# A four-layer kernel on eight cores: a row bounce moved to another queue, a conversion moved to other turns, key sums from an accumulator

## The diff under test

Five things are changed. The bounce of the gain and bias rows is issued by ScalarE's queue, in two turns (letter d), and no more by SyncE's; SyncE now waits for it only ahead of the second group of weights, and issues the adjacency and the third group of weights before the bounce of the query row. The conversion of the adjacency (c) comes later in ScalarE's turns. In some twenty places, on all engines, two waits that stand one behind the other change places. In layer 2 the key sums are taken from ScalarE's accumulator as it makes the exponentials, where VectorE reduced them, and VectorE's bias for the keys is made by two operations over both halves with a wait between them. All four strings of turns are new.

```diff
 ORDER = {
-    "act": "iipiiipaa1ai32311302c233133002213212100201i303i23203313212cc202c01313301123020203121131020103012013121220122313000300",
-    "pool": "ii1i320a01a2333a3222i1133120302012311i02301031201001332122002130",
-    "pe": "0h1230213ah12hh103hh1032haah1032a13123302132023303310322132121020121300332032032132112302012303013123010323213103213121230120101012102020132210221013300300",
-    "dve": "a023102131a1230a12013a323021032131330222310003213221303132032023213211303230121231200101310321000120120021213030",
+    "act": "ipipiidiada1a31i2i331032233i3001223122101020313c0c32203313212c20201333c011123022003111231020010312301122202231313100000",
+    "pool": "ii1320ia0ia213a3332221132310032020311i12301021001233120213002130",
+    "pe": "h012321301hah123hhh1320haah1230a131023302312032303303122312210212103130032032032132113202013023103123103230213103121231020101012102020122302213011330000",
+    "dve": "a012321310a312a10231a3232000312331310212320003231223103132032032132121303230121230120011313021002011020022131030",
 }
@@ sync @@
-            sp.wait_ge(s["p_turned"], 1)
-            sp.dma_start(kept[:, 0:2], side_rows[0:B, 0:2]).then_inc(s["p_kept"], 16)
             sp.dma_start(mask_bd[:], a["mask_bd"]).then_inc(s["ld_mask"], 16)
-            sp.wait_ge(s["p_kept"], 16)
-            spread(sp.dma_start, 0, 2, "p_rows")
             sp.dma_start(rowvec[:], a["rowvec"].rearrange("(o n) -> o n", o=1).to_broadcast([P, len(ROWVECS) * C + 1])
                          ).then_inc(s["ld_row"], 16)
+            sp.wait_ge(s["p_kept"], 16)
             sp.dma_start(w[:, slice(*WEIGHT_LOADS[1])], a["w"][:, slice(*WEIGHT_LOADS[1])]).then_inc(s["ld_w1"], 16)
...
+            sp.dma_start(label[:], a["label"]).then_inc(s["ld_label"], 16)
+            sp.dma_start(adj[:], a["adj"]).then_inc(s["ld_adj"], 16)
+            sp.dma_start(w[:, slice(*WEIGHT_LOADS[2])], a["w"][:, slice(*WEIGHT_LOADS[2])]).then_inc(s["ld_w2"], 16)
             sp.wait_ge(s["p_qrow"], 1)
             sp.dma_start(kept[:, 2:3], side_rows[0:B, 2:3]).then_inc(s["p_kept_q"], 16)
-            sp.dma_start(label[:], a["label"]).then_inc(s["ld_label"], 16)
-            sp.dma_start(adj[:], a["adj"]).then_inc(s["ld_adj"], 16)
             sp.wait_ge(s["p_kept_q"], 16)
             spread(sp.dma_start, 2, 3, "p_rows_q")
-            sp.dma_start(w[:, slice(*WEIGHT_LOADS[2])], a["w"][:, slice(*WEIGHT_LOADS[2])]).then_inc(s["ld_w2"], 16)
@@ scalar @@
+            def rows_out():
+
+                yield
+                act.wait_ge(s["p_turned"], 1)
+                act.dma_start(kept[:, 0:2], side_rows[0:B, 0:2]).then_inc(s["p_kept"], 16)
+                yield
+                act.wait_ge(s["p_kept"], 16)
+                spread(act.dma_start, 0, 2, "p_rows")
+
...
+                act.wait_ge(*done("l1_zt", n))
                 act.wait_ge(s["p_gains"], 1)
-                act.wait_ge(*done("l1_zt", n))
...
-                        i = act.activation(k2t[n][:, k, b * S:(b + 1) * S], halves(X)[:, k, b * S:(b + 1) * S], ACT.Exp, bias=kb[n][:, k, b:b + 1])
+                        i = act.activation(k2t[n][:, k, b * S:(b + 1) * S], halves(X)[:, k, b * S:(b + 1) * S], ACT.Exp, bias=kb[n][:, k, b:b + 1],
+                                           accum_out=krec[n][:, k, b:b + 1])
@@ tensor @@
...
+                pe.wait_ge(*done("l1_h", n))
                 pe.wait_ge(s["ld_w0"], 16)
-                pe.wait_ge(*done("l1_h", n))
@@ vector @@
...
-                for k in range(KC):
-                    bias = V("L2bk", k)
-                    i = dve.scalar_tensor_tensor(kb[n][:, k], kmax[n][:, k], bias, bias.to_broadcast([P, TB]), ALU.subtract, ALU.add)
-                i.then_inc(s["l2_kb", n], 1)
+                bias = bc(V("L2bk"), 2, TB)
+                dve.tensor_tensor(kmax[n][:], kmax[n][:], bias, ALU.subtract).then_inc(s["l2_kmb", n], 1)
+                dve.wait_ge(*done("l2_kmb", n))
+                dve.tensor_tensor(kb[n][:], kmax[n][:], bias, ALU.add).then_inc(s["l2_kb", n], 1)
...
                 dve.wait_ge(*done("l2_ke", n))
                 kr = krec[n][:].rearrange("p k b -> p (k b)")
-                dve.tensor_reduce(kr, k2t[n][:].rearrange("p k (b r) -> p (k b) r", b=TB), AX.X, ALU.add).then_inc(s["l2_ksum", n], 1)
-                dve.wait_ge(*done("l2_ksum", n))
                 dve.reciprocal(kr, kr).then_inc(s["l2_krec", n], 1)
```

More of the change, by code:

```diff
@@ L42 @@
 ORDER = {
-    "act": "iipiiipaa1ai32311302c233133002213212100201i303i23203313212cc202c01313301123020203121131020103012013121220122313000300",
-    "pool": "ii1i320a01a2333a3222i1133120302012311i02301031201001332122002130",
-    "pe": "0h1230213ah12hh103hh1032haah1032a13123302132023303310322132121020121300332032032132112302012303013123010323213103121230120101012102020132210221013300300",
-    "dve": "a023102131a1230a12013a323021032131330222310003213221303132032023213211303230121231200101310321000120120021213030",
+    "act": "ipipiidiada1a31i2i331032233i3001223122101020313c0c32203313212c20201333c011123022003111231020010312301122202231313100000",
+    "pool": "ii1320ia0ia213a3332221132310032020311i12301021001233120213002130",
+    "pe": "h012321301hah123hhh1320haah1230a131023302312032303303122312210212103130032032032132113202013023103123103230213103121231020101012102020122302213011330000",
+    "dve": "a012321310a312a10231a3232000312331310212320003231223103132032032132121303230121230120011313021002011020022131030",
 }
@@ L58 @@
         l1_h1 n1b_st n1b_mv l1_a l1_x2 n2_st n2_mv
-        l2_kmax l2_kb l2_qv l2_qmax l2_ksum l2_krec l2_qsum l2_qrec l2_ctxs
+        l2_kmax l2_kmb l2_kb l2_qv l2_qmax l2_krec l2_qsum l2_qrec l2_ctxs
         l2_yr n2b_st n2b_mv l2_hv l2_s0 l2_s1 l2_og l2_x3
@@ L356, in tile @@
                 yield
+                pool.wait_ge(*done("l2_krec", n))
                 pool.wait_ge(s["ld_mask"], 16)
-                pool.wait_ge(*done("l2_krec", n))
                 pool.tensor_tensor(krec_bd[n], bc(bc(mask_bd[:], 1, KC), 1, TB),
@@ L364, in tile @@
                 yield
+                pool.wait_ge(*done("l3_nz", n))
                 pool.wait_ge(s["p_rows_q"], 32)
-                pool.wait_ge(*done("l3_nz", n))
                 pool.tensor_tensor(qb[n], qself_row[:, n], nz[n][:, 0:1].to_broadcast([P, C]), ALU.mult).then_inc(s["l3_qn", n], 1)
@@ L379, in tile @@
                 yield
+                pool.wait_ge(*done("l3_o", n))
                 pool.wait_ge(*done("l3_sfb", n))
-                pool.wait_ge(*done("l3_o", n))
                 pool.tensor_tensor(att[n][:, 0], att[n][:, 0], sfb[n][:], ALU.add).then_inc(s["l3_add", n], 1)
@@ L502, in tile @@
                 yield
+                act.wait_ge(*done("l2_yt", n))
                 act.wait_ge(s["p_gains"], 2)
-                act.wait_ge(*done("l2_yt", n))
                 by_sample(h2[n], X, gain2, bias2, n, range(1)).then_inc(s["l2_h", n], 1)
@@ L543, in tile @@
                     act.activation(p3t[n][:, d], bank.rearrange("p (j r) -> p j r", r=P), ACT.Copy).then_inc(s[f"l3_pts{d}", n], 1)
-            turns("act", {"p": keys(), "i": clear(), "a": side_work(), "c": cast(),
+            turns("act", {"p": keys(), "i": clear(), "a": side_work(), "d": rows_out(), "c": cast(),
                           "0": tile(0), "1": tile(1), "2": tile(2), "3": tile(3)})
@@ L626, in tile @@
                 yield
+                pe.wait_ge(*done("p_key", n))
                 pe.wait_ge(s["ld_ident"], 16)
-                pe.wait_ge(*done("p_key", n))
                 for b in range(TB):
@@ L634, in tile @@
                 yield
+                pe.wait_ge(*done("p_gt", n))
                 pe.wait_ge(s["ones_set"], 1)
-                pe.wait_ge(*done("p_gt", n))
                 for b in range(TB):
@@ L644, in tile @@
                 yield
+                pe.wait_ge(*done("p_stat", n))
                 pe.wait_ge(s["ld_const"], 16)
-                pe.wait_ge(*done("p_stat", n))
                 for k in range(KC):
@@ L713, in tile @@
                 yield
+                pe.wait_ge(*done("l2_xn", n))
                 pe.wait_ge(s["ld_w1"], 16)
-                pe.wait_ge(*done("l2_xn", n))
                 project_t(X, "L2k", lambda k: xn[n][:, k], P).then_inc(s["l2_k", n], 1)
@@ L752, in tile @@
                 yield
+                pe.wait_ge(*done("l3_xts", n))
                 pe.wait_ge(s["ld_w2"], 16)
-                pe.wait_ge(*done("l3_xts", n))
                 project_row(X[:, 0:C], "L3s", x3t[n])
@@ L764, in tile @@
                 yield
+                pe.wait_ge(*done("l3_sft", n))
                 pe.wait_ge(*done("l3_tm", n))
-                pe.wait_ge(*done("l3_sft", n))
                 sft_b = sft[n].rearrange("p k (b r) -> p k b r", b=TB)
@@ L798, in tile @@
                     yield
+                    pe.wait_ge(*done(f"l3_p{d}", n))
                     if d == 1:
                         pe.wait_ge(*done("l3_vbd", n))
-                    pe.wait_ge(*done(f"l3_p{d}", n))
```

(26 more changed lines are left out.)

## The program it belongs to

```python
x = L0(x, r=cond, u=cond)   # channel mask: key = r ** (1/mean(x)), keep the upper half, rescale
# layer 1: norm scaled and shifted by rows made from cond, 16 heads over 64 positions
h = gamma * ln(x) + beta                      # gamma, beta = cond @ Wg.T + bg, cond @ Wb.T + bb
att = softmax(q @ k.T) / D ** 0.5
h1 = (att @ v) @ Wp.T + bp + x
x = gamma * ln(h1) + beta + h1
# layer 2: linear attention; keys are normalised over the 64 positions
q, k, v = softmax(xn @ Wq + bq, -1), softmax(xn @ Wk + bk, axis=1), xn @ Wv + bv
ctx = einsum('bnhd,bnhl->bhdl', k, v);  y = q @ ctx
x = x + cond * (silu(ln(y) * (1 + scale) + shift) @ out_W + out_b)
# layer 3: graph attention in two directions, 20 keys for each sample
self_feat = concat(x, q_exp) @ W_self.T + b_self
for d in range(2):
    A = adj (int32, 11 labels) or its transpose, 20 keys
    aff = where(A.sum(-1) > 0, q @ k.T / 4, -9e15) + (A @ w_bias + b_bias)
    output += softmax(aff) @ kv, through Wout
out = x + relu(output)
```

## Baseline

| | before |
|---|---|
| median of 3 runs | 140.24 us (139.92 to 140.99) |
| the profiled execution's own time | 139.47 us |
| its span, slowest core | 137.7 us (cores 135.1 to 137.7) |
| busy: TensorE, VectorE, ScalarE, GpSimd | 116.5, 95.8, 74.9, 49.1 us |
| granted TensorE clock, mean | 0.964 of full speed on that core |
| read from device memory | 10.33 MB |

### One profiled run, no edit

How to read it: one execution, slowest core, us unless ns; L and a number is a source line. 1 busy time by engine, 2 the same in 40 slices (tenths; PEclk the granted TensorE clock), 3 DMA queues, 4 the chain that set the end, 5 groups by cost and what they waited for, 6 DMA issues and landing times.

```text
span 137.7 us, 3422 instructions; the slowest of 8 cores (135.1 to 137.7 us)
## 1 busy us (share of the span) xinstructions
PE 116.5 (85%) x1324; PEld 98.0 (71%) x1324; DVE 95.8 (70%) x270; ACT 74.9 (54%) x192; POOL 49.1 (36%) x87
## 2 busy tenths in 40 slices
PE   0789999989921999989898898999999999999800
PEld 0787697978810787868676666897989998988700
DVE  0249889984860548979999999979954774418980
ACT  2990005557505579596774876545155419697700
POOL 1100002432060000757685677243830358206240
PEclk9999999999996589999999999999999999999995
DMA  6899219999789700000000000000000000000004
GB/s 123 179 317 313 72 34 203 268 315 249 179 177 278 313 8 0 5 0 0 0 2 5 0 2 0 0 5 0 0 5 0 0 5 2 5 0 7 0 0 152
DMA packets 4674, 11.09 MB, mean 81 GB/s; under 512 B 692, under 2 KB 3132, under 8 KB 4164
## 3 DMA queue, kind: packets, MB, share of 16 engines
q1 hardware_dynamic: 4082, 10.50, 28.2%
q10 hardware_dynamic: 576, 0.38, 1.3%
HBM read 10.33 MB, written 0.55 MB: 79 GB/s over the span
## 4 chain that ended last, share of the span: by engine, by line
PE 44%; DMA 19%; DVE 19%; ACT 6%; issue 4%; SPq 3%; ACTq 1%; DVEq 0%
DMA adj<-in_adj 14%; PE bank L554 10%; PE bank L562 6%; DMA x<-in_x 4%; PE bank L568 3%; PE bank L691 3%; PE bank L794 3%; PE bank L632 3%; DVE stats L867 3%; PE bank L759 2%; PE bank L700 2%; PE bank L684 2%; ACT vbd L532 2%; PE bank L813 2%; DVE z L948 2%
## 5 line engine op out<-in xcount | busy, mean ns | idle before, releaser
L327 POOL TENSOR_TENSOR rstd<-mv,neg_half 128x1 f32<-128x1 f32 x16 | 9.1, 570 | 27.1 <-DVE mv L869 27.1
L554 PE MATMUL bank<-orow,w 128*128 128x40 f32 (+1 forms) x128 | 15.6, 278 | 0.0
L554 PEld LDWEIGHTS bank<-orow,w 128*128 128x128 f32 x128 | 15.0, 192 | 0.5 <-issue 0.2
L554 PE MATMUL bank<-ht,w 128*128 128x128 f32 x96 | 13.8, 291 | 1.2 <-ACT ht L482 0.8
L554 PEld LDWEIGHTS bank<-ht,w 128*128 128x128 f32 x96 | 12.3, 202 | 2.6 <-issue 2.5
L562 PE MATMUL bank<-w,ht 128*128 128x256 f32 x48 | 11.8, 381 | 0.0
L684 PE MATMUL bank<-kbd,q1t 64*64 64x256 f32 x64 | 5.0, 449 | 5.7 <-ACT vbd L460 5.7
L929 DVE TENSOR_REDUCE nmax<-bank 128x16 f32<-128x1024 f32 x4 | 4.8, 1222 | 7.1 <-PE bank L684 7.1
L562 PEld LDWEIGHTS bank<-w,ht 128*128 128x128 f32 x48 | 8.5, 190 | 0.8
L343 POOL TENSOR_TENSOR x<-h,sample_rows 128x256 f32<-128x256 f32 x4 | 3.1, 770 | 15.9 <-DVE h L943 15.9
L445 ACT ACTIVATE z<-x,nmean,rstd 128x256 f32<-128x256 f32 x8 | 4.8, 603 | 7.1 <-POOL nmean L332 7.1
(11 more groups left out here) (159 smaller groups left out, 313.4 us busy)
## 6 DMA issues: line engine op xcount, KB each, us to landing
w<-in_w SPq DMA_DIRECT2D x2, 1024.0 KB, 11.9
w<-in_w SPq DMA_DIRECT2D x1, 1792.0 KB, 10.7
sample_rows<-kept SPq DMA_DIRECT2D x2, 512.0 KB, 7.0
rowvec<-in_rowvec SPq DMA_DIRECT2D x1, 896.5 KB, 9.5
adj<-in_adj SPq DMA_DIRECT2D x1, 880.0 KB
first_w<-in_first_w SPq DMA_DIRECT2D x1, 768.0 KB, 11.8
first_w<-in_first_w SPq DMA_DIRECT2D x1, 512.0 KB, 6.7
cond_row<-in_cond SPq DMA_DIRECT2D x2, 256.0 KB, 14.1
```

The lines of the kernel that those rows point to most:

```text
L327: pool.tensor_tensor(rstd[n][:], mv[n][:, 1:2], neg_half[:], ALU.pow).then_inc(s[name + "_rs", n], 1)
L554: i = pe.matmul(dst[:, mh * n:(mh + 1) * n], W(name, k, mh * P, mh * P + P), rhs(k), start=(k == 0), stop=(k == KC - 1))
```

## Measured

The kernel now needs 7.5% less time.

| | before | after |
|---|---|---|
| median | 140.12 us (139.92 to 140.99, 4 runs) | 129.90 us (129.62 to 144.53, 4 runs) |
| undisturbed runs of after | | 129.62, 129.78, 130.02 us |
| ratio | 1 | 0.9253 (95% interval 0.9201 to 0.9306) |
| profiled execution: time, span | 139.47, 137.7 us | 130.02, 128.2 us |
| busy: TensorE, VectorE, ScalarE, GpSimd | 116.5, 95.8, 74.9, 49.1 us | 112.8, 94.5, 76.0, 48.6 us |

One more execution of the changed kernel took 144.53 us with two cores of one die at a granted clock of 0.84; it is left out of the ratio, and without it the median is 129.78 us.

What follows compares the result with a forecast made beforehand. The prediction took ScalarE's order, not its load, as the limit where the change acts, with VectorE limiting from 60 to 84 us; 140.2 - 8.2 - 0.5 + 1.0 = 132.5 us, range 129.5 to 136.

Steps and rivals of the forecast that it cites:

- two terms: Ahead of layer 1's energy products: 5.7 us of TensorE idle behind ScalarE's early conversion plus 2.5 us low clock, 8.2 us.
- The clock term: TensorE after the idle time, granted clock 0.67 from 44 to 52 us: 0.9 + 1.0 + 0.6 = 2.5 us more.
- both terms come through to the end: The 8.2 us survives: TensorE sets the pace from 84 to 120 us, VectorE's stretch before it moves forward.
- the one for the new turns: Waits that the shorter first layer uncovers in the new turns: 1 us charged against the gain.
- The key sums: 60 to 84 us: VectorE loses four 0.30 us reductions, ScalarE takes sixteen accumulating activations; at most 0.5 us in favour.
- The row bounce: On ScalarE's queue it holds ScalarE for a stretch in which it waited 10.65 us anyway, so costs nothing.
- The turned waits: Waits that change places were put at hundredths of a microsecond each.

## Afterwards

### Why the prediction was right, and where its sum was off

The prediction was 132.5 us with a range of 129.5 to 136; the kernel takes 129.9 us. The main cause was named rightly, the sum was 2.6 us too high, and the measured time lies near the lower end of the range.

**The main cause is one wait in ScalarE's order.** ScalarE's turn for converting the adjacency stood ahead of a copy that layer 1's energy products need. On the slowest core it waited 5.54 us for a load that landed at 42.9 us, and TensorE stood idle 5.73 us behind it. With that one turn moved later and nothing else changed, the kernel took 132.12 us against 140.05, 7.9 us of the 10.2 us; with the turn put back early in the changed kernel it lost about 7.6 us again. The prediction's two terms for it, 5.7 us of idle time and 2.5 us of low clock, came to 8.2 us; by the ratio of that run (0.9422) the gain is 8.1 us.

**The clock term is real and was sized at the upper end of what was measured.** After the idle time the granted clock was 0.67 from 44 to 52 us, a mean of the two levels: 0.50, which is 1.2 GHz, from 44 to 48 us, and mostly the full 2.4 GHz behind that; sixteen energy products took 1.99 us, where they take 1.09 us at the full clock. With TensorE kept busy through most of the stall by 40 small products, the clock stayed at 1.00 on two cores whose loads landed at 42.77 and 42.95 us, and their spans were 135.1 and 135.3 us; cores of the kernel before with loads at 42.73 and 42.89 us had 136.9 and 137.7 us. That makes 1.6 to 2.6 us for the clock, against the 2.5 us predicted from durations at either level. The Trainium skill says in "TensorE: Matmul & The Clock Gate", section "HAM oscillation — how this bites in real kernels", that a long enough wait for data throttles the array again, so that the work behind the wait starts cold. This case agrees: the low clock followed an idle time of 5.73 us, and one of 2.96 us behind 4.54 us of small products, and did not follow those of 0.69 and 2.20 us behind the same products.

**That both terms come through to the end was right.** The prediction argued that TensorE sets the pace from 84 to 120 us and that the nearly full stretch of VectorE before it can move forward as a whole. In the kernel with that one turn moved, layer 3's first product with the labels starts at 78.25 us instead of 86.64 us, and the span is 129.9 us against 137.7.

**The step that failed is the one for the new turns.** The prediction charged 1 us, an estimate from no row, for waits that the shorter first layer would uncover in them. With all the new turns and nothing else, the kernel before took 131.20 us (ratio 0.9319), and with the later conversion alone 132.12 us (0.9422): the other turns gain 0.9 us by the medians and 1.4 us by the ratios, where a loss of 1 us was put down. This is 1.9 to 2.4 of the 2.6 us of the error. Where it shows: from 52 to 84 us TensorE is busy 28.87 us of 32 with only the conversion late, 30.02 us with all the new turns, and 30.84 us in the changed kernel; and from the last energy products of layer 1 to the first labels product of layer 3 the three take 35.6, 35.0 and 34.1 us, on every core. The prediction had read VectorE's 11.06 and 11.32 us of 12 as a limit; but from 52 to 84 us its busy time stays at 29.1 to 29.7 us in all three, while the same stretch holds more of TensorE's work. An engine that is busy nine tenths of the time still left room for another order of its work.

**The key sums** were put at no more than 0.5 us in favour, and that size holds. With them put back on VectorE the changed kernel took 130.49 us, 0.6 us more by the medians, though the intervals of the two ratios (0.9269 to 0.9359 and 0.9201 to 0.9306) overlap. The stretch from layer 1's last energy products to layer 3's first labels product shows the sign plainly: 34.57 to 34.60 us on the eight cores with the sums on VectorE, 34.13 to 34.15 us in the changed kernel. The reading behind the term was loose: one reduction takes 0.39 us, where the prediction counted 0.30, and only three of the four stood between 60 and 84 us, the fourth at 91.6 us, so that the 1.2 us of VectorE's time came out right by luck.

**The row bounce was said to cost nothing, and with the old turns that was wrong.** ScalarE did wait in that stretch, but its wait ended before the bounce did. It sends the spread of the rows first and copies the gains behind it, at 22.57 us instead of 20.50 us, and TensorE's first projection of layer 1 starts at 24.55 us instead of 23.81 us (both kernels with the old turns and a late conversion). The new turns put the first copy of the gains ahead of the spread, and there the cost is less sure: the first projection starts at 22.77 to 24.68 us on the eight cores of the changed kernel and at 23.82 to 25.36 us on those of the same kernel with the sums on VectorE, against 22.98 to 24.08 us with the new turns and the bounce on SyncE's queue. The changed kernel with only the bounce put back was not run.

**The turned waits** were put at hundredths each, and no row or run has them alone. With the old turns, the bounce, the load order, the turned waits and the key sums together make 132.06 us against 132.12 us; as layer 1 starts some 0.7 us later there, the others may give some of it back. With the new turns, the bounce, the load order and the turned waits together take 0.4 us out of the stretch from layer 1's energy products to layer 3 (34.97 to 34.99 us without them, 34.57 to 34.60 us with them). Which of them does it stays open.

### What to carry to other kernels

When an engine waits for a load, look at what stands behind that instruction in the same engine's order: here a 0.6 us conversion whose result nothing read for another 40 us held up TensorE for 5.7 us. Add to the idle time what the granted clock takes after it, from the durations of one shape at either level (here 0.9 us for sixteen products, 1.6 to 2.6 us in all). And read a busy share of nine tenths as nearly full only for the order of work at hand: a new order of the same instructions made this kernel 0.9 to 1.4 us faster.

### What was not expected of the hardware

The same load of 880 KB does not land at the same time on the eight cores. In the kernel before it was issued at 22.6 to 24.8 us and waited for until 40.2 to 42.9 us, 16.8 to 19.2 us after its issue; in the kernel with the stall filled it was waited for until 44.9 us, 20.5 us after its issue. Where an engine waits for it, the cores differ by 2.6 us in span (135.1 to 137.7 us) or, with the clock kept up on some and not on others, by 7.6 us (132.5 to 140.1 us); where none waits for it, by 1.4 us (126.8 to 128.2 us).

An accumulating activation of 128x64 shows as two rows, the activation at its old 0.3 us and a read of the accumulator of 0.21 us. The two overlap in part: four of them took 0.35 us longer together, 0.09 us for each.
